# Maxima over partitions through TensorE, weight loads issued by ScalarE, and another order of works

**Profile.** One profiled execution on the slowest core, in us unless ns is written; L12 is line 12 of the kernel. 1 busy time (PEld: TensorE's weight loads), 2 busy tenths in 40 slices (PEclk: granted clock), 3 DMA queues, 4 the chain that ended last, 5 costly groups with the idle time before them and its releaser, 6 DMA issues. The chain is left out here.

```text
span 2309.7 us, 64337 instructions
## 1 busy us (share of the span) xinstructions
PE 2140.4 (93%) x21452; PEld 1925.9 (83%) x21452; DVE 1898.4 (82%) x3800; ACT 1571.3 (68%) x4395; POOL 1301.1 (56%) x1666
## 2 busy tenths in 40 slices
PE   1369999999999999999999999999999949999997
PEld 1259999899989989999989998998988848999996
DVE  3779999888888888888888888887888636888886
ACT  4666777777676767777767777776677427777775
POOL 1245666555555565556556555555555324777777
PEclk9579999999999999999999999999999979999999
DMA  8564556454445545554445554444443014444440
GB/s 248 125 106 88 84 92 160 97 90 84 84 82 86 94 82 90 93 92 83 82 82 89 85 96 89 82 85 79 85 80 56 20 59 170 156 140 141 152 148 24
DMA packets 442362, 228.57 MB, mean 99 GB/s; under 512 B 296046, under 2 KB 418416, under 8 KB 437232
## 3 DMA queue, kind: packets, MB, share of 16 engines
q1 hardware_dynamic: 435792, 209.88, 44.8%
q0 software_dynamic: 6432, 16.92, 2.1%
HBM read 162.31 MB, written 65.20 MB: 98 GB/s over the span
## 5 line engine op out<-in xcount | busy, mean ns | idle before, releaser
L1222 PE MATMUL outp<-weights,hTh 128*128 128x256 f16 x4096 | 740.4, 273 | 1.2 <-issue 1.0
L1207 PE MATMUL hid<-x1Th,weights 128*128 128x256 f16 x4096 | 689.5, 273 | 2.8 <-DVE hTl L1524 1.5
L1222 PE MATMUL outp<-weights,hTl 128*128 128x256 f16 x2048 | 559.2, 273 | 0.1
L1207 PE MATMUL hid<-x1Tl,weights 128*128 128x256 f16 x2048 | 558.8, 273 | 0.0
L1052 ACT ACTIVATE hTh<-hid 128x512 f16<-128x512 f32 x512 | 302.5, 591 | 261.4 <-PE hid L1207 259.4
L1222 PEld LDWEIGHTS outp<-weights,hTh 128*128 128x128 f16 x4096 | 401.0, 98 | 46.8 <-issue 1.7
L1207 PEld LDWEIGHTS hid<-x1Th,weights 128*128 128x128 f16 x4096 | 397.8, 98 | 50.0 <-DVE hTl L1524 3.3
L1524 DVE SCALAR_TENSOR_TENSOR hTl<-hid,hTh 128x512 f16<-128x512 f32 x512 | 346.1, 680 | 69.8 <-ACT hTh L1052 69.8
L1035 ACT ACTIVATE prob<-prob,neg_max 128x128 f32<-128x128 f32 x1024 | 395.6, 393 | 1.0 <-DVE neg_max L1474 0.6
L871 POOL TENSOR_SCALAR gate_of<-tokT 128x128 f32<-128x128 int32 x512 | 274.6, 547 | 50.0 <-issue 22.4
L1539 DVE SCALAR_TENSOR_TENSOR acc<-outp,gate,acc 128x256 f32<-128x256 f32 x448 | 212.8, 476 | 31.2 <-PE outp L1222 26.0
(11 more groups left out here) (191 smaller groups left out, 4527.9 us busy)
## 6 DMA issues: line engine op xcount, KB each, us to landing
qkT<-qk_scratch SPq DMA_DIRECT2D x384, 128.0 KB
weights<-w_pairs SPq DMA_DIRECT2D x35, 1024.0 KB, 4.8
qk_scratch<-parts SPq DMA_DIRECT2D x96, 256.0 KB, 3.1
qkT<-sorted_rows SPq DMA_DIRECT2D x35, 260.0 KB, 4.8
x_sb<-in_x SPq DMA_DIRECT2D x32, 256.0 KB, 6.7
x_down_r<-x_down_scratch SPq DMA_DIRECT2D x64, 128.0 KB, 5.0
v_scratch<-v_tok SPq DMA_DIRECT2D x64, 128.0 KB, 4.1
v_h<-v_scratch SPq DMA_DIRECT2D x64, 128.0 KB
```

Source lines behind the costliest of these rows:

```text
L1207: mm = pe.matmul(hid[n % 2][:, c * T:(c + 1) * T], pin(w, k, first), x1T[v][:, k, :], start=(m == 0), stop=(m == len(terms) - 1))
L1222: mm = pe.matmul(outp[n % 2][:, 0:D], hT[w][:, e % 2, c, j * P:(j + 1) * P], second("pout", v, e * C1 + c), start=(m == 0), stop=(m == len ...
```

**Timings so far.**

| | before |
|---|---|
| median of 3 runs | 2308.56 us (2307.62 to 2308.58) |
| profiled execution, its own time | 2311.47 us |
| span of its profile | 2309.7 us |
| TensorE matmul busy | 2140.4 us, 93% |
| VectorE busy | 1898.4 us, 82% |
| ScalarE busy | 1571.3 us, 68% |
| GpSimd busy | 1301.1 us, 56% |
| mean granted TensorE clock | 0.967 of full |

**Reference program.**

```python
x = layernorm(x + attn(x, qkv_kernel, qkv_bias))        # 16 heads, causal softmax
x = layernorm(x + xattn(x, ctx, itok, proj_in, proj_out))
#   h = relu(einsum('edi,bsi->bsed', proj_in, x)); o = einsum('eid,bsed->bsei', proj_out, h)
#   8 experts, all computed; gate = weights summed by the expert number in itok
x = layernorm(x + ffn(x, ...))
#   4 experts, each token takes the one of its largest logit: gelu(x @ W1[e] + b1[e]) @ Wo + bo + x,
#   with a layer norm of its own
```

**Modification.** The maximum over partitions no longer runs on GpSimd. TensorE transposes the column of maxima into a PSUM bank, VectorE reduces the row and multiplies a small identity by it, and TensorE spreads the result to all partitions by a product with ones. The bank is one that the outputs of the second stage use. The reduction on a constant is dropped, and VectorE waits for the constants only where it needs them. The 26 weight loads are issued by ScalarE in place of SyncE, some of them in later iterations. ORDER is new on all five engines, and so are the places in ONCE. In the table of SyncE, x's factors, q, k and v leave for memory one step further ahead than before (`qk_out` 2 to 3, `x_down_out` 3 to 4, `v_out` 2 to 3), and `choose` 2 and 3 stand one step later.

```diff
 ORDER = {
...
     "SP": [
-        ("v_out", 0, 0, 2), ("gate_load", 0, 0, 1), ("qk_out", 0, 0, 2), ("x_down_out", 0, 0, 3), ("v_in", 0, 0, 2),
-        ("x_down_in", 0, 0, 3), ("qk_in", 0, 0, 2), ("gather_out", 0, 0, 1), ("x_load", 0, 0, 4),
-        ("gather_in", 0, 0, 1), ("gather_out", 1, 0, 1), ("residual", 0, 0, 1), ("gather_in", 1, 0, 1),
+        ("x_load", 0, 0, 4), ("qk_in", 0, 0, 2), ("gather_out", 0, 0, 1), ("v_in", 0, 0, 2), ("gather_out", 1, 0, 1),
+        ("gather_in", 0, 0, 1), ("residual", 0, 0, 1), ("gather_in", 1, 0, 1), ("gate_load", 0, 0, 2),
+        ("x_down_out", 0, 0, 4), ("qk_out", 0, 0, 3), ("v_out", 0, 0, 3), ("x_down_in", 0, 0, 4),
 }
...
 ONCE = {
-    "PE": {},
+    "PE": {
+        (-4, 46): [("wq_redt", 0), ("wq_reduce", 0)],
+        (-3, 23): [("redt", 0)],
+        (-3, 30): [("reduce", 0)],
+        (1, 17): [("redt", 1), ("reduce", 1)],
+    },
     "ACT": {
-        (-4, 35): [("top", 0), ("top", 1), ("top", 2)],
-        (-4, 36): [("wq_hi", 0), ("top", 3)],
-        (-3, 0): [("wq_hi", 1), ("top", 4), ("top", 5)],
...
+        (-4, 31): [("load", 0), ("load", 1), ("load", 2), ("load", 3), ("load", 4), ("load", 5)],
+        (-4, 32): [("load", 6), ("top", 0), ("load", 7), ("top", 1)],
+        (-4, 33): [("top", 2), ("top", 3), ("load", 8), ("load", 9), ("top", 4), ("wq_hi", 0), ("load", 10), ("load", 11), ("load", 12), ("load", 13), ("top", 5), ("wq_hi", 1)],
...
     "DVE": {
-        (-3, 6): [("wq_top", 0), ("places", 0), ("wq_top", 1), ("wq_red", 0), ("wq_scale", 0)],
...
+        (-4, 51): [("wq_top", 0)],
+        (-4, 52): [("wq_top", 1)],
+        (-4, 53): [("wq_red", 0), ("wq_part", 0)],
+        (-4, 54): [("wq_scale", 0)],
...
+        (-3, 64): [("red", 0)],
+        (-3, 70): [("part", 0), ("scale", 0)],
+        (1, 30): [("red", 1)],
+        (1, 34): [("part", 1)],
+        (1, 37): [("scale", 1)],
...
     "POOL": {
-        (-4, 3): [("wq_reduce", 0)],
-        (-3, 13): [("reduce", 0)],
-        (-2, 15): [("reduce", 1)],
     },
     "SP": {
-        (-4, 10): [("wq_load", 0)],
-        (-4, 11): [("wq_load", 1), ("const_load", 0), ("load", 0), ("load", 1), ("load", 2), ("load", 3), ("load", 4), ("load", 5), ("load", 6), ("load", 7), ("load", 8)],
-        (-3, 4): [("load", 9), ("load", 10), ("load", 11), ("load", 12), ("load", 13)],
-        (-3, 10): [("load", 14)],
-        (-3, 11): [("load", 15), ("load", 16), ("load", 17), ("load", 18), ("load", 19), ("load", 20), ("load", 21), ("load", 22)],
-        (-2, 1): [("load", 23)],
-        (-2, 4): [("load", 24)],
-        (-2, 5): [("load", 25), ("const_load", 1)],
-        (4, 10): [("store_w1", 0)],
+        (-4, 0): [("wq_load", 0), ("wq_load", 1)],
+        (-3, 0): [("const_load", 0)],
+        (-3, 9): [("const_load", 1)],
+        (4, 0): [("store_w1", 0)],
...
         @block.scalar
         def _(act):
 
+            def load_weights(m):
+                src = chunk_dram(*WCHUNKS[m])
+                to = chunk_values(m)
+                to = to if len(src.shape) == 2 else to.rearrange("p (c n) -> p c n", n=src.shape[-1])
+                act.dma_start(to, src).then_inc(chunk_loaded[m], 16)
+
             def start_work(name, m):
+                if name == "load":
+                    load_weights(m)
...
-            pool.wait_ge(const_pool, made + 5)
-            pool.partition_all_reduce(reduced[:, :], minus_half[:, 0:1], P, bass.bass_isa.ReduceOp.max).then_inc(const_pool, 1)
-
-            def start_work(name, part):
-                if name == "wq_reduce":
-                    pool.wait_ge(wqkv_scale, 3)
-                    pool.partition_all_reduce(top5a[:, 6:7], top5[:, 6:7], P, bass.bass_isa.ReduceOp.max).then_inc(wqkv_scale, 1)
-                if name == "reduce":
-                    pool.wait_ge(top_reduced, part + 1)
-                    c0, c1 = ((0, 2), (2, 5))[part]
-                    pool.partition_all_reduce(top5a[:, c0:c1], top5[:, c0:c1], P, bass.bass_isa.ReduceOp.max).then_inc(scales, 1)
-
...
+            def turn(bank, steps, c0, c1):
+
+                pe.transpose(bank[0:c1 - c0, 0:P], top5[:, c0:c1], ident[:, :]).then_inc(steps, 1)
+
+            def spread(bank, steps, c0, c1):
+
+                pe.matmul(bank[:, P:P + c1 - c0], ones32[0:c1 - c0, :], top_diag[0:c1 - c0, 0:c1 - c0], start=True, stop=True).then_inc(steps, 1)
+
+            def start_work(name, part):
+                if name == "wq_redt":
+                    pe.wait_ge(wqkv_scale, 3)
+                    turn(outp[0], wqkv_scale, 6, 7)
+                if name == "wq_reduce":
+                    pe.wait_ge(wqkv_scale, 6)
+                    spread(outp[0], wqkv_scale, 6, 7)
+                if name == "redt" and part == 0:
+                    pe.wait_ge(wqkv_scale, 8)
+                    pe.wait_ge(top_reduced, 1)
+                    turn(outp[0], scales, 0, 2)
+                if name == "redt" and part == 1:
+                    pe.wait_ge(scales, 9)
+                    pe.wait_ge(top_reduced, 2)
+                    pe.wait_ge(o_summed, OUTPUTS)
+                    turn(outp[1], scales, 2, 5)
+                if name == "reduce" and part == 0:
+                    pe.wait_ge(scales, 3)
+                    spread(outp[0], scales, 0, 2)
+                if name == "reduce" and part == 1:
+                    pe.wait_ge(scales, 12)
+                    spread(outp[1], scales, 2, 5)
...
+                if it_is(s, 0) and n == 0:
+                    pe.wait_ge(scales, 5)
+                if it_is(s, 1) and n == 1:
+                    pe.wait_ge(scales, 14)
...
-            dve.wait_ge(const_pool, 29)
...
+                if name == "wq_part":
+                    dve.wait_ge(const_pool, 29)
+                    dve.wait_ge(wqkv_scale, 4)
+                    dve.tensor_reduce(top_row[0:1, :], outp[0][0:1, 0:P], AX.X, ALU.max).then_inc(wqkv_scale, 1)
+                    dve.wait_ge(wqkv_scale, 5)
+                    dve.tensor_scalar(top_diag[0:1, 0:1], ident[0:1, 0:1], top_row[0:1, 0:1], None, ALU.mult).then_inc(wqkv_scale, 1)
                 if name == "wq_scale":
-                    dve.wait_ge(wqkv_scale, 4)
-                    dve.tensor_scalar(pow2[:, 6:7], top5a[:, 6:7], 2.0 ** -40, None, ALU.max).then_inc(wqkv_scale, 1)
-                    dve.wait_ge(wqkv_scale, 5)
...
+            def find_part(part):
+                first, many = ((0, 2), (9, 3))[part]
+                dve.wait_ge(scales, first + 1)
+                dve.tensor_reduce(top_row[0:many, :], outp[part][0:many, 0:P], AX.X, ALU.max).then_inc(scales, 1)
+                dve.wait_ge(scales, first + 2)
+                dve.tensor_scalar(top_diag[0:many, 0:many], ident[0:many, 0:many], top_row[0:many, 0:1], None, ALU.mult).then_inc(scales, 1)
+
             def find_scales(part):
                 if part == 0:
-                    done, c0, c1 = 0, 0, 2
+                    dve.wait_ge(scales, 4)
+                    done, c0, c1, largest_of = 3, 0, 2, outp[0][:, P:P + 2]
                     factors = ((0, 2, 2.0 ** 7),)
                 else:
-                    dve.wait_ge(scales, 7)
+                    dve.wait_ge(scales, 13)
+                    dve.tensor_copy(top5a[:, 2:5], outp[1][:, P:P + 3]).then_inc(scales, 1)
+                    dve.wait_ge(scales, 14)
                     dve.scalar_tensor_tensor(out=top5a[:, 4:5], in0=top5a[:, 2:3], scalar=float(D), in1=top5a[:, 4:5],
                                              op0=ALU.mult, op1=ALU.add).then_inc(scales, 1)
...
```

**Predicted.** The prediction took TensorE to bound most of the run, and latency the first 175 us. Gains of 17 us by the first scaling of q and k and 8 us more sum to 25 us: 2284 us, range 2262 to 2308 us.

**After the run.** Change in run time: -0.88%.

The changed kernel takes 2289.93 us (median of 4 runs, 2288.4 to 2292.42), against 2308.57 us before in the same comparison: 18.6 us less, ratio 0.9912 with a 95% interval of 0.9888 to 0.9935. The profiled execution took 2290.26 us, its span is 2288.5 us.

What follows compares the result with a forecast made beforehand.

Steps and rivals of the forecast that it cites:

- Faster, to about 2284 us, between 2262 and 2308: Whole kernel: predicted 2284 us, range 2262 to 2308 us; faster by over 0.2% given 0.82, slower 0.10.
- the sum of 25 us: Start of the kernel: 17 us by the first scaling of q and k, plus 8 us up to 165 us.
- The wait of VectorE for GpSimd's constants and first reduction, and GpSimd's idle time before it scales x: Start: 6 us from VectorE's first work following x's arrival; about 5 us of GpSimd idle, less 2 us for TensorE's turn.
- the 6 that were put down to it: Start: VectorE's first work, no longer waiting for GpSimd's all-reduce, would follow the arrival of x, gaining 6 us.
- 8 us from freeing SyncE's queue of weight loads: Start: two weight loads held SyncE's queue 9.6 us before the broadcast of x's factors; loads on ScalarE regain 8 us.
- 17 us by the first scaling of q and k: Start: the three latency terms together gain 17 us by VectorE's first scaling of q and k, at 42.2 us before.
- 8 us together with the later all-reduce: Steps up to 165 us: the later all-reduce and tighter order estimated at 8 us more, an eighth of VectorE's idle.
- The end moves with it, since TensorE is saturated behind.: After the start: the 25 us gained there would reach the end of the kernel, as TensorE is saturated behind.
- That part can give little: Most of the run: TensorE is the limit, no layer matmul is removed, its only sizeable wait 9.4 us in three stops.
- The way to end slower, one more wait in each step: Loop: new order and ScalarE's 26 load issues could add 1.3 us in each of 32 steps, 42 us, giving 2325 us.

**Why the kernel became faster, and where the prediction missed.**

The main cause is the new orders of works, and their gain is made in the loop. With the new orders alone, the maxima on GpSimd again and the loads issued by SyncE again, the kernel takes 2295.1 us against 2309.8 (ratio 0.994, 0.9918 to 0.9962); with the whole change 2289.9 against 2308.6 (0.9912, 0.9888 to 0.9935). So about two thirds of the gain is theirs. From step 4 to step 28 the kernel with the orders alone gains 15.8 us on the kernel before, and the changed one 14.6 us. (A step is counted here from its first transpose of x1, the result of attention.)

The smaller part is the maxima through TensorE, and it is seen in the first steps. By step 4 the changed kernel is 4.1 us ahead of the kernel before; with the maxima on GpSimd again it is 2.3 us behind, and that in two kernels, one with the loads on ScalarE and one with them on SyncE. In the times this is 3 us with the loads on ScalarE (2293.0 against 2289.9), within the uncertainty, and 7 us with the loads on SyncE (2295.1 against 2286.8; there VectorE also waited for the constants at its start). Loads issued by ScalarE bring nothing that shows: with SyncE issuing them the kernel takes 2286.8 us.

- **Faster, to about 2284 us, between 2262 and 2308.** Measured 2289.9 us. The direction and the range held. That the size came near is luck in good part: the sum of 25 us was made of the start, which is worth 4.1 us by step 4, and the loop, which had no term in it, gave 14.6 us.
- **The wait of VectorE for GpSimd's constants and first reduction, and GpSimd's idle time before it scales x: 9 us together.** Both went, and x is scaled 13.4 us earlier, at 12.8 us. (VectorE begins on x at 10.6 us in place of 14.5, as x itself lands at 10.2 us: 3.9 us and not the 6 that were put down to it.) For the first scaling of q and k they are worth nothing by themselves: with the maxima back on GpSimd, its idle time of 8.8 us came back and x was scaled at 23.6 us, yet q and k were first scaled at 38.0 us against 37.5. The GPSIMD Engine Reference of the Trainium skill, section 2.1 Instruction dispatch, has the first call to a freshly loaded kernel pay about 6 us with no instruction in the profile; the trace agrees on the kind, with 5.8 to 9.3 us before three of the four calls in that run, and shows 7.1 and 8.8 us behind calls as well, before ordinary work.
- **8 us from freeing SyncE's queue of weight loads.** This step failed. Behind the hold of the queue stood another wait: the store of x's factors has to land before their broadcast can be issued. Before the change it landed at 29.7 us and the broadcast was issued at 32.9 us, so the queue held it for 3.2 us and not for 8. After the change the store was issued 7.8 us earlier but took 15.6 us to land in place of 8.9, and landed only 1.1 us earlier. With the loads back on SyncE it took 13.6 us, and that kernel took 2286.8 us, no longer than the change. With ScalarE's later loads held back it took 9.6 us. So the weights' traffic adds some 6 us to the store, whoever issues the loads, and the store is slow without it too. DMA: Bandwidth & Descriptors of the Trainium skill, section Issuing engines are not separate DMA queues, states that DMAs started by different engines run on the same 16 DMA engines, and that issuing from several engines saves only the time of issuing. The trace agrees: a queue of its own didn't spare the store the traffic.
- **17 us by the first scaling of q and k.** Measured 4.8 us: 3.1 us from the free queue, 1.1 us from the store's landing, the rest behind the broadcast. By step 0's transposes of x1 the lead was 14.6 us all the same, and 13.9 us with the orders alone. So the order of the first steps, put at 8 us together with the later all-reduce, makes nearly the whole lead there.
- **"The end moves with it, since TensorE is saturated behind."** This failed. From step 0 to step 4 the changed kernel gives 10.5 us back: TensorE is not quite saturated there. It is busy 168.3 of the 175 us from 175 to 350 us, where it was busy for all 175. Works that were done earlier before now stand in these steps: VectorE does two maxima and twelve low parts of the weights in that stretch, 19.7 us, where it did eight low parts in 14.6 us. That these works are what the time is given back to is argued from the waits, most of which are for VectorE; no run moves them alone. The second exchange of maxima stands in step 1, where TensorE waits 2.5 us for it and the granted clock, 0.97 over the step, costs an estimated 1.7 us more, the missing share times the step's 58.6 us. With the maxima on GpSimd that wait is 7.2 and 7.3 us, and step 1 takes 64.1 and 63.9 us in place of 58.6.
- **"That part can give little", of the loop.** This failed by taking a total of 9.4 us in three waits for all that the loop could give. They stood in single steps of 57 to 61 us among steps of 53.8, and behind two of the three the granted clock fell (0.86 over 25 us around the longest), which cost an estimated 5.1 us more, the missing share of the clock of these steps, 0.97 and 0.94, times their length. From step 4 to step 28 the change gains 14.6 us. The chain is: GpSimd's second scatter of a step starts late in every seventh step, by 7 us in the longest case before; ScalarE's x2_norm, which normalises the second stage's result into the buffer that the scatter reads, must wait for its landing; in the old order everything on ScalarE that feeds TensorE stood behind it. In the new order the scatter is late too, by 9.3 us in the same step, and TensorE waits 1.3 us there in place of 4.5. With x2_norm put earlier again in the new order, four such steps took 58.4 to 63.7 us and the kernel 2342.6 us, so the place of this piece is shown to decide what a late scatter costs. That it does all of the loop's gain isn't shown, as it was never moved without a loss elsewhere. The cover has a limit: where the scatter was late by 10.4 and 10.9 us, in two other runs of the new order, the step took 58.1 and 58.7 us. The late start of the scatter itself is in every trace, and none tells its cause.
- **The way to end slower, one more wait in each step.** It didn't come: an ordinary step takes 53.75 us, against 53.80. It was a real risk: with x2_norm moved alone in the old order each step grew by 2.4 us, as VectorE then waited for it to free `acc`, the sum over the experts, and the kernel took 2378.5 us.

**What to carry to other kernels.**

When a wait is rare and long, look at the steps that hold it, not at its share of the span: list the time of each step and ask what every long one has in common. A piece that waits for a DMA belongs behind the pieces that feed the bottleneck, but it can be moved only together with the pieces on other engines that wait for it. And before a start-up gain is added to the end, follow it to the first step in which the bottleneck is saturated: work that the start no longer does may be done there.

**What the runs showed of the hardware.**

- Of the two indirect DMAs that GpSimd issues in a step, the second starts late in every seventh step, for the tokens of steps 3, 10, 17, 24 and 31, in all eight traces and so in any order. It begins 3.5 to 12.3 us after the first there, against some 1.5 us in the other steps, with nothing in the profile to wait for.
- A store of x's factors (two of 0.5 KB, in elements of 4 bytes, issued by SyncE) landed 8.4 to 9.6 us after its issue in the four traces in which at most four weight loads of 512 KB were in flight when it was issued, and 13.6 to 15.6 us after it in the four with six or seven. Loads on a queue of their own didn't help: the longest is among those. With the later loads held back, 5.4 of the store's 9.6 us passed while the DMA engines moved nothing.
- GpSimd's partition_all_reduce takes 0.37 to 0.42 us in the kernel with the maxima put back. Ahead of three of the four calls it sat idle for 5.8 to 9.3 us, where the profile shows nothing to wait for. Behind two of them it sat idle before its next ordinary work too, for 7.1 us, and for 8.8 us, of which 7.4 came after its last input was ready.
